# Graph attention: weighed slots as the stationary operand in the heads and in layer 2, with ScalarE and GpSimd reordered

## What was changed

In the heads and in layer 2 each weighed slot is now the stationary operand, in four quarters of 128 columns, and the identity is what streams: the sum comes out already transposed. The copy `ag`, the transposes of the sum and the second copy fall away; one copy from PSUM to `aT` remains. In the heads, the sums alternate between banks 0 and 2, and bank 3 takes the product with the weights; the later stages of the pipeline run one step earlier, and ScalarE copies the own rows first in its loop. In layer 2, ScalarE's loop now has the own rows' copy first, then the weighing, then `norm`, then the copies of the sum and of the next layer's turned rows, and the halves; TensorE multiplies the sum one iteration later but first in its loop; the two halves of the projection use banks 7 and 1 instead of one; GpSimd centres before it weighs.

```diff
 add_up (TensorE)
-                            for k in range(n):
-                                mm = pe.matmul(to, ident[:, :], wbuf[:, i % NWB, k, :],
-                                               start=(u != 2 and c == 0 and k == 0),
-                                               stop=(c == len(parts) - 1 and k == n - 1))
+                            for k in range(n):
+                                first, last = c == 0 and k == 0, c == len(parts) - 1 and k == n - 1
+                                if u == 2:
+                                    mm = pe.matmul(to, ident[:, :], wbuf[:, i % NWB, k, :], start=False, stop=last)
+                                else:
+                                    for q in range(4):
+                                        mm = pe.matmul(to[:, q * P:(q + 1) * P], wbuf[:, i % NWB, k, q * P:(q + 1) * P],
+                                                       ident[:, :], start=(first and q == 0), stop=(last and q == 3))
...
 heads (ScalarE)
+                    if (m + 1) % HEADS == 0 and (m + 1) // HEADS < NT:
+                        ... copy of the own rows, moved up from below
                     if 0 <= m - 6 < NT * HEADS:
                         act.wait_ge(chunk_summed, last_chunk(1, *heads_job(m - 6)) + 1)
                         if m - 6 >= 2:
-                            act.wait_ge(agg_turned, m - 6 - 1)
-                        act.activation(ag[:, m % 2, :], bank(0), ACT.Copy).then_inc(agg_out, 1)
-                    if 0 <= m - 7 < NT * HEADS:
-                        act.wait_ge(agg_turned, m - 7 + 1)
-                        if m - 7 >= 2:
-                            act.wait_ge(z_made, m - 7 - 1)
-                        act.activation(aT[:, (m - 7) % 2, :], bank(2 + (m - 7) % 2), ACT.Copy).then_inc(aggT_made, 1)
+                            act.wait_ge(z_made, m - 6 - 1)
+                        act.activation(aT[:, m % 2, :], bank(2 * (m % 2)), ACT.Copy).then_inc(aggT_made, 1)
...
 heads (TensorE)
-                        turn(bank(2 + j % 2), ag[:, j % 2, :]).then_inc(agg_turned, 1)
...
 layer 2 (ScalarE)
                 for m in range(-1, NT + 10):
-                    weigh(3, m - 1, 0)
-                    t = m - 2
-                    if 0 <= t < NT:
-                        act.wait_ge(chunk_summed, last_chunk(3, t) + 1)
-                        if t >= 2:
-                            act.wait_ge(turned, TURN_OF["sum", t - 2] + 1)
-                        act.activation(ag[:, t % 2, :], bank(t % 2), ACT.Copy).then_inc(agg_out, 1)
                     if 0 <= m + 1 < NT:
                         if m + 1 >= 2:
                             act.wait_ge(q_made, 3 * NT + m)
                         take_turned(hTo[:, (m + 1) % 2, :])
-                    if 0 <= t < NT:
+                    weigh(3, m - 1, 0)
+                    norm(3, m - 4)
+                    t = m - 2
+                    if 0 <= t < NT:
+                        act.wait_ge(chunk_summed, last_chunk(3, t) + 1)
                         if t >= 2:
                             act.wait_ge(z_made, NT * HEADS + t - 1)
-                        take_turned(aT[:, t % 2, :])
+                        act.activation(aT[:, t % 2, :], bank(0), ACT.Copy).then_inc(aggT_made, 1)
                     ...
                     halves(3, m - 7, (0, 1))
-                    norm(3, m - 4)
                     exp(3, m)
...
 layer 2 (TensorE): order in an iteration
-    turn own rows (m + 1); turn the sum (m - 2); turn the next layer's rows (m - 6); half 0 (m - 7);
-    queries (m + 1); weights times the sum (m - 2); half 1 (m - 7); add_up (m - 1)
+    weights times the sum (m - 3); turn own rows (m + 1); turn the next layer's rows (m - 6);
+    queries (m + 1); halves 0 and 1 (m - 7); add_up (m - 1)
...
 layer 2 (GpSimd)
+                            if u == 3:
+                                centre(3, m - 4)
                             if u in (2, 3):
                                 weigh(u, m - 1, 0)
...
-                            if u == 3:
-                                centre(3, m - 4)
```

More of the change, by code:

```diff
@@ L99 @@
 for m in range(-1, NT + 10):
-    for what, t in (("own", m + 1), ("sum", m - 2), ("next", m - 6)):
+    for what, t in (("own", m + 1), ("next", m - 6)):
         if 0 <= t < NT:
@@ L196, in program @@
         sc2 = take(BY_RANK[0] * B)
-        hTo, ag, aT, zA, zB = (work[:, 2 * i:2 * i + 2, :] for i in range(5))
+        hTo, aT, zA, zB = (work[:, 2 * i:2 * i + 2, :] for i in range(4))
         hT3 = zA
@@ L354, in program @@
         summed = sem("summed")
-        agg_out = sem("agg_out")
-        agg_turned = sem("agg_turned")
         aggT_made = sem("aggT_made")
@@ L579, in near @@
                                 load_self(1, m // HEADS + AHEAD)
-                            if m >= 8 and (m - 8) % HEADS == 0:
-                                store_h2((m - 8) // HEADS - 1)
+                            if m >= 7 and (m - 7) % HEADS == 0:
+                                store_h2((m - 7) // HEADS - 1)
                     else:
@@ L765, in near @@
                         for m in range(NT * HEADS + 10):
-                            if 0 <= m - 8 < NT * HEADS:
-                                add_leaky(m - 8)
+                            if 0 <= m - 7 < NT * HEADS:
+                                add_leaky(m - 7)
                             if heads_job(m - 4):
@@ L922, in halves @@
                             act.wait_ge(half_stored[m % NPS], 16 * (m // NPS))
-                        b = bank(4 + q) if l == 0 else bank(7)
+                        b = bank(4 + q) if l == 0 else bank(7 - 6 * q)
                         act.activation(nstage[:, m % NPS, :], b[:, 0:4 * RW], ACT.Copy).then_inc(half_staged, 1)
@@ L1031, in near @@
                 for m in range(-2, NT * HEADS + 10):
+                    if (m + 1) % HEADS == 0 and (m + 1) // HEADS < NT:
+                        t = (m + 1) // HEADS
+                        act.wait_ge(own_turned, t + 1)
+                        if t >= 2:
+                            act.wait_ge(q_made, 2 * (t - 1))
+                        act.activation(hTo[:, t % 2, :], bank(4), ACT.Copy).then_inc(ownT_made, 1)
                     if m >= HEADS and m % HEADS == 0:
                         exp(1, m // HEADS - 1)
-                    j = m - 8
+                    j = m - 7
                     if j >= HEADS and j % HEADS == 0:
@@ L1054, in near @@
                             act.wait_ge(wo_summed, j - 1)
-                        act.activation(zA[:, j % 2, :], bank(2 + j % 2), ACT.Identity, scale=0.2, bias=bh[:, h:h + 1])
-                        act.activation(zB[:, j % 2, :], bank(2 + j % 2), ACT.Relu, scale=0.8,
+                        act.activation(zA[:, j % 2, :], bank(3), ACT.Identity, scale=0.2, bias=bh[:, h:h + 1])
+                        act.activation(zB[:, j % 2, :], bank(3), ACT.Relu, scale=0.8,
                                        bias=bh[:, HEADS + h:HEADS + h + 1]).then_inc(z_out, 1)
-                    if (m + 1) % HEADS == 0 and (m + 1) // HEADS < NT:
-                        t = (m + 1) // HEADS
-                        act.wait_ge(own_turned, t + 1)
-                        if t >= 2:
-                            act.wait_ge(q_made, 2 * (t - 1))
-                        act.activation(hTo[:, t % 2, :], bank(4), ACT.Copy).then_inc(ownT_made, 1)
                     if heads_job(m - 4):
@@ L1097, in near @@
                 for m in range(-1, NT + 10):
+                    if 0 <= m + 1 < NT:
+                        if m + 1 >= 2:
+                            act.wait_ge(q_made, 3 * NT + m)
+                        take_turned(hTo[:, (m + 1) % 2, :])
                     weigh(3, m - 1, 0)
+                    norm(3, m - 4)
                     t = m - 2
@@ L1295, in half @@
                 m = 2 * (NT * (l // 3) + t) + q
-                b = bank(4 + q) if l == 0 else bank(7)
-                if l == 0 and t >= 1:
+                b = bank(4 + q) if l == 0 else bank(7 - 6 * q)
+                if t >= 1:
                     pe.wait_ge(half_staged, m - 1)
-                if l == 3:
-                    pe.wait_ge(half_staged, m)
                 for i in range(2):
@@ L1340, in add_up @@
                     if u == 1:
-                        to = bank(0)
+                        to = bank(2 * (job(1, t, h) % 2))
                     elif UNITS[u]["add"]:
@@ L1344, in add_up @@
                     else:
-                        to = bank(t % 2)
+                        to = bank(t % 2 if u == 2 else 0)
                     if UNITS[u]["add"]:
@@ L1414, in near @@
                     if 0 <= m - 5 < NT * HEADS:
-                        if m - 5 >= 1:
-                            pe.wait_ge(agg_out, m - 5)
+                        if m - 5 >= 2:
+                            pe.wait_ge(aggT_made, m - 6)
                         add_up(1, *heads_job(m - 5))
@@ L1419, in near @@
                         j = m - 6
```

(35 more changed lines are left out.)

## The program it belongs to

```python
def _L1_gnn_ref(x, graph, Wh, bh, Wo, bo, gamma, beta):
    def _gat_layer(h, mask, b):
        scores = jnp.einsum('...nd,...md->...nm', h, h)
        attn = jax.nn.softmax(jnp.where(mask, scores, NEG), axis=-1)
        return jnp.einsum('...nm,...md->...nd', attn, h) + b
    h = jnp.einsum('bnc,hdc->bhnd', x, Wh)
    out_h = _gat_layer(h, mask[None, None], bh[None, :, None, :])
    cat = jnp.transpose(out_h, (0, 2, 1, 3)).reshape(B, N, H * D)
    h2 = jnp.einsum('bnk,dk->bnd', leaky_relu(cat, 0.2), Wo)
    z2 = leaky_relu(_gat_layer(h2, mask[None], bo), 0.2)
    return layernorm(z2) * gamma + beta

def _L2_gnn_ref(X, A, weight, query, key_p):
    out, q, k = X @ weight, X @ query, X @ key_p
    att = leaky_relu(jnp.einsum('bnd,bmd->bnm', q, k), 0.01)
    att = softmax(jnp.where(adj[None] > 0, att, NEG_INF), axis=-1)
    return jnp.einsum('bnm,bmo->bno', att, out)

for layer in (0, 1, 2, 3):
    h = jnp.maximum(_layernorm(x), 0.0)
    x = x + layer_ref[layer](h, adj, ...)
```

## Where the time went without the edit

| what | us |
|---|---|
| measured time, median of 3 | 1673.04 (1667.5 to 1674.67) |
| profiled execution, its own time | 1676.99 |
| its span in the trace | 1675.2 |
| PE, DVE, ACT, POOL busy | 1106.5, 1235.5, 843.4, 1011.4 |
| slots added up with the identity, L1366 | 507.0 busy in 1044 instructions |
| stretch 510 to 620 (heads): PE, DVE busy of 110 | 104.53, 107.96 |
| stretch 620 to 685 (heads, the tile of 13 slots): PE, DVE busy of 65 | 44.42, 62.31 |
| stretch 1255 to 1357 (layer 2, first part): PE, DVE busy of 102 | 70.90, 89.36 |

### Profiler output for the unedited kernel

One profiled execution on the slowest core, in us unless ns is written; L12 is line 12 of the kernel. 1 busy time (PEld: TensorE's weight loads), 2 busy tenths in 40 slices (PEclk: granted clock), 3 DMA queues, 4 the chain that ended last, 5 costly groups with the idle time before them and its releaser, 6 DMA issues.

```text
span 1675.2 us, 14804 instructions
## 1 busy us (share of the span) xinstructions
PE 1106.5 (66%) x3605; PEld 606.6 (36%) x3605; DVE 1235.5 (74%) x1580; ACT 843.4 (50%) x2746; POOL 1011.4 (60%) x965
## 2 busy tenths in 40 slices
PE   0146655644998997699999957466527767755473
PEld 0024322212554554345555522122114445542131
DVE  7889587986999999957787059789749867625462
ACT  1025535672666665456656625556755556533131
POOL 2123486516987885576876668878448745307881
PEclk9998777877999999799999988777757869867796
DMA  9851565412230221011110044523035423116765
GB/s 327 215 182 57 177 189 155 142 38 82 82 88 26 83 70 37 13 35 42 44 45 7 13 144 126 144 81 101 19 113 172 138 75 108 39 49 209 207 189 157
DMA packets 101566, 176.75 MB, mean 106 GB/s; under 512 B 47488, under 2 KB 56224, under 8 KB 99424
## 3 DMA queue, kind: packets, MB, share of 16 engines
q0 software_dynamic: 31472, 102.93, 21.2%
q1 hardware_dynamic: 67280, 72.13, 13.7%
q10 hardware_dynamic: 2720, 0.68, 0.2%
HBM read 145.78 MB, written 34.10 MB: 107 GB/s over the span
## 4 chain that ended last, share of the span: by engine, by line
PE 29%; DVE 27%; POOL 19%; issue 11%; ACT 6%; DMA 4%; SPq 1%; DVEq 0%; ACTq 0%; POOLq 0%
PE PS L1366 15%; POOL big L695 10%; DVE big L1798 6%; POOL big L722 4%; DVE big L1790 3%; ACT big L995 3%; PE PS L1282 3%; DVE big L1794 2%; PE PS L1391 2%; PE PS L1427 2%; DMA big<-in_adj 2%; PE PS L1378 2%; DVE big L1682 2%; PE PS L1302 2%; DVE big L1782 2%
## 5 line engine op out<-in xcount | busy, mean ns | idle before, releaser
L1366 PE MATMUL PS<-big,ident 128*128 128x512 f32 x1044 | 507.0, 637 | 90.3 <-POOL big L722 66.8
L995 ACT ACTIVATE big<-big 128x64 f32<-128x64 f32 x1496 | 372.2, 337 | 189.5 <-DVE big L1755 111.0
L722 POOL TENSOR_TENSOR big<-big 128x512 f32<-128x512 f32 x373 | 378.7, 1046 | 120.5 <-DVE big L1755 101.3
L1366 PEld LDWEIGHTS PS<-big,ident 128*128 128x128 f32 x1044 | 207.9, 205 | 338.0 <-issue 243.5
L1798 DVE TENSOR_REDUCE big<-big 128x32 f32<-128x2048 f32 (+4 forms) x126 | 297.7, 2363 | 4.3
L1352 PE MATMUL PS<-big,ident 128*128 128x512 f32 x348 | 184.1, 688 | 128.8 <-ACT big L995 66.1
L1790 DVE TENSOR_TENSOR big<-big,PS 128x2048 f32<-128x2048 f32 (+4 forms) x84 | 198.5, 2363 | 63.1 <-PE PS L1378 60.5
L695 POOL DMA_INDIRECT big<-tab,SI x142 | 173.0, 1218 | 95.2 <-issue 40.4
L1282 PE MATMUL PS<-ident,big 128*128 128x128 f32 x640 | 105.3, 296 | 153.9 <-DMA big<-h_rows 67.2
L695 POOL DMA_INDIRECT big<-h_rows,SI x142 | 137.8, 971 | 51.1 <-issue 27.5
L1282 PEld LDWEIGHTS PS<-ident,big 128*128 128x128 f32 x640 | 84.1, 153 | 213.8 <-issue 84.8
(11 more groups left out here) (180 smaller groups left out, 1621.5 us busy)
## 6 DMA issues: line engine op xcount, KB each, us to landing
big<-in_adj SPq DMA_DIRECT2D x16, 1024.0 KB, 7.5
tab<-big SPq DMA_DIRECT2D x64, 132.0 KB
big<-tab SPq DMA_DIRECT2D x32, 264.0 KB
h_rows<-big SPq DMA_DIRECT2D x32, 256.0 KB
big<-h_rows SPq DMA_DIRECT2D x32, 256.0 KB
big<-in_x SPq DMA_DIRECT2D x16, 256.0 KB, 5.1
big<-xs SPq DMA_DIRECT2D x4, 1024.0 KB, 8.9
h_table<-big SPq DMA_DIRECT2D x16, 256.0 KB
```

Of the source, the lines that this page charges most:

```text
L722: ins = pool.tensor_tensor(bd(wbuf[:, i % NWB, j, :]), bd(rows[:, k + j, :]), over_d(S[:, h, k + j, :], B), ALU.mult)
L995: ins = act.activation(to, row, ACT.Copy, scale=S[:, h, k + j, b:b + 1])
L1366: mm = pe.matmul(to, ident[:, :], wbuf[:, i % NWB, k, :], start=(u != 2 and c == 0 and k == 0), stop=(c == len(parts) - 1 and k == n - 1))
```

## Timing with the edit

Run time went down by 1.5%.

The changed kernel takes 1646.29 us (median of 4 runs, 1642.95 to 1648.41) where the kernel before takes 1672.38 us beside it: a ratio of 0.9846, with a 95% interval of 0.9828 to 0.9864. That is 26.1 us less. The profiled execution took 1648.41 us, its span is 1646.6 us.

What follows compares the result with a forecast made beforehand. TensorE was taken to bound the late heads, VectorE the earlier heads, and VectorE's wait for ScalarE's square late layer 2. Savings of 8 us (heads) and 28 us (layer 2) sum to 36 us, giving 1637 us, range 1615 to 1664.

Steps and rivals of the forecast that it cites:

- 8 us from the heads: Late heads, last eight tiles: 14.1 us saved on turns, 5.6 us lost on slots, about 8 us net.
- The price of a slot and of a turn: Heads, TensorE: a slot costs 0.86 us, 0.03 us more in the new form; each job saves 0.44 us of turns.
- Time saved on TensorE earlier in the heads is mostly lost: Heads before the late stretch: VectorE is nearly always busy (107.96 of 110 us), so TensorE's savings there bring little.
- Three quarters of the wait for the square, 28 us: Late layer 2: the square right behind the weighing removes 28 us of VectorE's 37.0 us wait for ScalarE.
- The strongest way to a slower kernel: Late slots 0.1 us dearer (19 us lost), layer 2's later product as VectorE's new wait: about 1685 us; chance of slower 0.08.

## Looking back

### Why the prediction was right in direction and range, and wrong in both terms

The forecast was 1637 us, 36 us less, made of 8 us from the heads and 28 us from layer 2. Measured were 1646.29 us, 26.1 us less: the direction and the range held. But the terms came out nearly the other way round. With the heads changed alone the kernel takes 1653.73 us, 18.4 us below the 1672.16 us of the kernel before; layer 2's part adds some 7 us to that. That the sum stayed in the range is luck: one term was too small, the other too large.

**The main cause.** Most of the 26.1 us come from two things in the heads. Late in them TensorE is the limit, and there the turns of the sums fell away (7.9 us). Ahead of the tile of 13 slots a second bank for the sums let TensorE run one job ahead where it had to wait for ScalarE; with one bank put back the kernel is 8.6 us slower. In layer 2 the change built a ring of waits between ScalarE and TensorE that took back some 30 us of what it could have given: with nothing altered but ScalarE's copy of the own rows, put behind the weighing and the norm instead of first, the kernel takes 1615.97 us, 30.3 us below the changed one.

**The price of a slot and of a turn: right.** The prediction read 0.86 us for a slot streamed against the identity, 0.89 us for eight instructions of 128 columns with a changing stationary operand, and 0.44 us for the turns (transposes on TensorE) of one job's sum, and made 8 us of it for the last eight tiles. After the change a slot costs 0.894 us (4.47 us for five), and from the first sum of the last seven tiles to the start of the last, 27 jobs with 132 slots took 192.5 us instead of 200.4: 7.9 us less, where 27 times 0.44 less 132 times 0.035 is 7.3. Long rows of slots keep that pace: in the tile of 13 slots 104 instructions come to 11.6 us, 112 ns each, at a granted clock of 1.00 (the first of its four jobs took 13.3 us at 0.87). The record of one weight load is 192 ns there, longer than that pace, and in 11.66 us of such a row the loads are busy for 11.58 us and the products for all of it, so loads and products run side by side. The Trainium skill, "TensorE: Matmul & The Clock Gate", section "Architectural detail: the array is 16× 32×32, not 1× 128×128", says that TensorE's queue can pull weight loads ahead of matmuls in flight; the trace agrees with it, by those 192 ns against 112.

**"Time saved on TensorE earlier in the heads is mostly lost": this step failed for the heads.** The prediction put nothing down for the heads ahead of the last eight tiles, as VectorE is nearly always busy there. It looked at TensorE's work alone, left out the banks, and took ScalarE's copy of the sum to be off the path. But in the kernel before TensorE's sums in the heads waited 8.7 us for that copy, in eight waits, and with two banks they never wait for it. Counted from ScalarE's first copy of own rows, the sum of the tile of 13 slots started at 305.9 us before and starts at 297.7 us after, 8.2 us sooner. With the turned form kept but one bank for all sums, it starts at 305.4 us, and the kernel takes 1654.84 us, 8.6 us more than with two. The reason is in the order on ScalarE: the copy that frees the only bank stands behind the exponential of this big tile, which waits for VectorE's scores. TensorE then has one more job to do when those scores come. A further 2.5 us come from the pipeline that is one step shorter: from the start of the last sum to the last product were 8.7 us and are 6.2. The 8.2, 0.4 in the big tile, 7.9 and 2.5 us make the 19.0 us by which the heads are shorter in the two traces.

Not all of the 8.2 us is shown to be the bank's. From the big tile's scores to the start of its sum were 12.3 us before, are 8.5 us with two banks, and 11.7 us with the one bank put back: this part, 3 to 4 us, goes with the bank. The other 4.5 us are VectorE's, which had the scores 289.2 us after the first own copy where it was 293.7 before. Up to there it was idle for as long as before (13.3 and 13.5 us), but its instructions ran shorter (busy for 275.8 us instead of 280.4). With the one bank put back the scores came at 293.7 us again, but mostly in another way: VectorE idled for 16.8 us and was busy for 276.9. So that run shows what one bank costs in the new form, 8.6 us; it does not show that the kernel before lost VectorE's 4.5 us by its bank. Why VectorE's instructions were longer before the change stays open; which ones they were stands in the last section.

**"Three quarters of the wait for the square, 28 us": this step failed for layer 2.** Late in layer 2 VectorE waited 37.0 us for the squares that ScalarE makes for the norm, and the prediction counted on ScalarE's new order to take three quarters of that away. It took the order as a gain for the square alone. But ScalarE's copy of the own rows, now ahead of the weighing, waits for TensorE's turn of these rows, and that turn stands on TensorE behind the adding of the tile before. So a weighing cannot begin until the adding before it has ended, and the next adding needs that weighing. The rounds, 12.8 to 13.2 us before, became 13.68 us in the late stretch: product, turn, copy, weighing, norm, copy, adding, one behind the other. VectorE, with some 10 us of work in each, still waited 28.2 us for the square there (in 120 us), where it had waited 37.0 (in 118 us). With the copy behind the weighing the rounds are 10.83 us apart, VectorE is busy for 30.88 of 32.4 us, and the stretch from the last product of the heads to layer 3's first result falls from 548.9 to 514.7 us. In that order layer 2 gives 37.8 us (1653.73 less 1615.97), more than the 28 us forecast; the order that the change chose forbade it.

**The strongest way to a slower kernel** was slots that lose their pace in long rows (they don't), together with layer 2's product, one iteration later, as VectorE's new wait. That wait did come, but it is small: 13.4 us in five waits over all of layer 2, where the kernel before had none, and 5.2 us of them, once, in the late stretch from 1330 to 1450 us.

### What to carry to other kernels

When a loop on one engine is put in a new order, follow the first wait of the new order back through the other engine's loop: a short copy put ahead of long work hands that work the copy's whole wait, here the end of the adding it was meant to overlap. When a transposed result is wanted, make the summed data stationary and stream the identity: in 32-bit numbers a slot cost 4% more here (0.894 us instead of 0.859), and the copy and the turns fell away. And where a single bank ties an engine to a copy that stands behind another engine's slow step, a second bank can be worth a whole job there (8.6 us in this kernel), even if steady jobs show no gap.

### What the runs showed of the hardware that was not expected

Some small VectorE instructions with two operands in SBUF (in the rows neither of them is `PS`) take many times their usual length while GpSimd works. In the kernel before, VectorE and GpSimd in the heads:

```profile
580.56 7.05 DVE L1739 TENSOR_TENSOR big<-big,SI 128x224 f32<-128x224 f32 x1
581.11 1.28 POOL L729 TENSOR_TENSOR big<-big 128x512 f32<-128x512 f32 x1
582.33 5.04 POOL L722 TENSOR_TENSOR big<-big 128x512 f32<-128x512 f32 x5
...
587.65 0.56 DVE L1743 TENSOR_REDUCE mx<-big 128x32 f32<-128x224 f32 x1
588.24 0.39 DVE L1744 TENSOR_TENSOR big<-big,mx 128x224 f32<-128x224 f32 x1
```

The first addition takes 7.05 us and ends as GpSimd's six instructions end; one of the same size, just after, takes 0.39 us. The same addition took 4.10 us in the changed kernel. The Trainium skill, "SBUF — State Buffer", section "Who interferes with whom", says that a VectorE instruction with two SBUF inputs contends with a GpSimd instruction that reads SBUF, that the loser blocks fully, and that `tensor_reduce` never does; the trace agrees in that the additions stretch and the reductions beside them do not, and it shows a wait through six GpSimd instructions in a row, not one. Over the heads up to the scores of the tile of 13 slots, the instructions of this kind that took over 1.4 us are five before, 17.7 us together, and four after, 10.1 us. Against the shortest of the same shape VectorE's stretched instructions lost 17.6 us there before and 13.0 us after, which is nearly all of the 4.7 us by which it was busy longer before. With the heads changed alone, and with the copy in layer 2 moved, they lost 13.4 and 13.3 us, and with one bank put back 14.0 us. What moved them was not isolated, and a few us of any difference here can be theirs.
